# Wider batches for head picks, row maxima, sums and key projections, and a later value projection in the rotary stage

### Which function is being tuned?

```python
scores = jnp.einsum('bhql,bhkl->bhqk', q, k) / math.sqrt(HEAD)   # 16 heads, HEAD = 8
scores = jnp.where(mask, NEG_INF, scores)                        # causal layer only
ctx = jnp.einsum('bhqk,bhkl->bhql', jax.nn.softmax(scores, axis=-1), v)
...
NUM_HEADS, NUM_GROUPS, KEY_WIDTH = 16, 4, 64                      # grouped layer
# Wq: 128 x 1024, Wk and Wv: 128 x 256, Wpost: 1024 x 128
```

### What was edited?

In the width-8 stages `pick` takes all heads of a sequence in one call of 8 transposes, with a permutation matrix as the second operand; of each 128 columns written, 36 stay and the next transpose overwrites the rest. In the rotary stage the value projection goes from unit 1 to unit 3. In the grouped stage a pair is made of two heads of different key groups (`head_of`), so that each key is projected once, into one half of the partitions; row maxima, their placing and the sums go by four pairs, twice a sequence, and `both` has eight buffers. The diff, cut to its core (the same renumbering of waits and of the first sequences' order is left out):

```diff
@@ -559,7 +559,7 @@
     COLS = 32
-    MQ, MV, MP, MO, MN, MX = (1, 1, 3, 4, 5, 5) if causal else (1, 1, 4, 5, 7, 7)
+    MQ, MV, MP, MO, MN, MX = (1, 1, 3, 4, 5, 5) if causal else (1, 3, 4, 5, 7, 7)
     DI, DY, DF, PX, AK = (0, 2, 2, 3, 2) if causal else (3, 6, 5, 6, 4)
@@ -1252,17 +1252,19 @@
-            def pick(i, h):
-                pe.wait_ge(raw_ready, 4 * i + 2 * h + 2)
-                if h == 0 and i == 0:
+            def pick(i):
+                pe.wait_ge(raw_ready, 4 * i + 4)
+                if i == 0:
                     pe.wait_ge(g.loaded["shared"], 48)
-                if h == 0 and i >= 1:
+                if i >= 1:
                     pe.wait_ge(f_ready, i)
-                for j in (2 * pair(i, h), 2 * pair(i, h) + 1):
-                    for t in range(T):
+                for t in range(T):
+                    for j in range(NG):
                         o = (t * NH + HG * j) * DV
-                        last = mm(ps[:, 7, o:o + HG * DV], raw[:, j, t * P:(t + 1) * P], g.pick[:, :], start=True, stop=True)
-                return last
+                        last = nc.tensor.transpose(ps[:, 7, o:o + P], raw[:, j, t * P:(t + 1) * P], g.pick[:, :])
+                last.then_inc(picked, 1)
@@ -1299,7 +1301,6 @@
                     values_last(1)
-                    pick(i3, 0)
                 if u == 1 and ip in valid:
@@ -1310,6 +1311,7 @@
                         rotated(ip)
+                if u == MV and ip in valid:
                     for t in range(T):
@@ -1319,10 +1321,8 @@
                     row_maxima(i1, 0)
-                if u == MP - 1 and i3 in valid and i3 != LASTS:
-                    pick(i3, 0)
                 if u == MP and i3 in valid:
-                    pick(i3, 1).then_inc(picked, 1)
+                    pick(i3)
                 if ip in valid:
@@ -2586,7 +2586,12 @@
-GQA = [("wq", NH * D64), ("wk", NG * P), ("wv", NG * D64), ("wpost", NH * D64)]
+GQA = [("wq", NH * D64), ("wk", NG * D64), ("wv", NG * D64), ("wpost", NH * D64)]
+def head_of(pair, h):
+    return HG * (2 * (pair // HG) + h) + pair % HG
@@ -2614,19 +2619,19 @@
             for part in ("hi", "lo"):
-                K[part][k] = over.sb(f"k_{part}{k}", [P, NG, SEQ], F32R)
+                K[part][k] = over.sb(f"k_{part}{k}", [P, NG // 2, SEQ], F32R)
         V = [st.sb(f"V{k}", [P, T, NG, D64]) for k in range(3)]
         sum_cols = st.sb("sum_cols", [P, NG, COLS])
-        rowmax = [st.sb(f"rowmax{k}", [P, T, NG, 2, 2]) for k in range(2)]
-        mrow = [st.sb(f"mrow{k}", [HG, SEQ], F32R) for k in range(2)]
+        rowmax = [st.sb(f"rowmax{k}", [P, T, 2, 2, HG]) for k in range(2)]
+        mrow = [st.sb(f"mrow{k}", [2 * HG, SEQ], F32R) for k in range(2)]
         maxima = over.sb("maxima", [P, NG, 2, SEQ], F32R)
+        both = [over.sb(f"both{k}", [P, 2, SEQ]) for k in range(S)]
         over = Overlay(nc, "a2", w["offset"], w["gu_hi_bytes"])
...
         probs = [st.sb(f"probs{k}", [P, 2, T, SEQ]) for k in range(4)]
-        both = [st.sb(f"both{k}", [P, 2, SEQ]) for k in range(4)]
         recip = st.sb("recip", [P, SEQ])
...
@@ -2691,15 +2696,15 @@
         def _(sp):
-            def place(i, j):
-                sp.wait_ge(mrow_ready, NG * i + j + 1)
+            def place(i, b):
+                sp.wait_ge(mrow_ready, 2 * i + b + 1)
                 if i >= 1:
-                    sp.wait_ge(sT_ps, S * (i - 1) + 2 * j + 2)
+                    sp.wait_ge(sT_ps, S * (i - 1) + HG * (b + 1))
                 else:
...
                 for h in range(2):
-                    sp.dma_start(maxima[D64 * h:D64 * h + 1, j, :, :].bitcast(F32),
-                                 mrow[j % 2][2 * h:2 * h + 2, :].bitcast(F32)).then_inc(mrow_placed[j], 16)
+                    sp.dma_start(maxima[D64 * h:D64 * h + 1, 2 * b:2 * b + 2, :, :].bitcast(F32),
+                                 mrow[b][HG * h:HG * h + HG, :].bitcast(F32)).then_inc(mrow_placed[b], 16)
...
@@ -2765,10 +2768,10 @@
                 pool.wait_ge(exp_done, n + 1)
-                if n >= 4:
-                    pool.wait_ge(sums_ps, (n - 4) // 2 + 1)
+                if i >= 1:
+                    pool.wait_ge(sums_ps, 2 * (i - 1) + u // HG + 1)
                 p = probs[u % 4]
-                nc.gpsimd.tensor_tensor(both[u % 4][:, :, :], p[:, :, 0, :], p[:, :, 1, :], ALU.add).then_inc(both_ready, 1)
+                nc.gpsimd.tensor_tensor(both[u][:, :, :], p[:, :, 0, :], p[:, :, 1, :], ALU.add).then_inc(both_ready, 1)
...
@@ -3048,17 +3047,15 @@
-            def high_k(i, n):
-                act.wait_ge(k_ps, 2 * i + n + 1)
-                nc.scalar.activation(K["hi"][i % 3][:, 2 * n:2 * n + 2, :], halves(bank_k(i, n)), ACT.Copy).then_inc(k_hi, 1)
-            def row(i, j):
-                act.wait_ge(max_ps, NG * i + j + 1)
-                if j >= 2:
-                    act.wait_ge(mrow_placed[j - 2], 32 * (i + 1))
-                elif i >= 1:
-                    act.wait_ge(mrow_placed[j + 2], 32 * i)
-                nc.scalar.activation(mrow[j % 2][:, :], ps[0:HG, 0, 0:SEQ], ACT.Copy, scale=-1.0).then_inc(mrow_ready, 1)
+            def high_k(i):
+                act.wait_ge(k_ps, i + 1)
+                nc.scalar.activation(K["hi"][i % 3][:, :, :], halves(bank_k(i)), ACT.Copy).then_inc(k_hi, 1)
+            def row(i, b):
+                act.wait_ge(max_ps, 2 * i + b + 1)
+                if i >= 1:
+                    act.wait_ge(mrow_placed[b], 32 * i)
+                nc.scalar.activation(mrow[b][:, :], ps[0:2 * HG, 0, 0:SEQ], ACT.Copy, scale=-1.0).then_inc(mrow_ready, 1)
@@ -3075,7 +3072,7 @@
                     n = S * i + u - 4
-                    act.wait_ge(sums_ps, n // 2 + 1)
+                    act.wait_ge(both_ready, n + 1)
                     act.wait_ge(pv_ps, n + 1)
...
@@ -3250,13 +3241,13 @@
                             rows = slice(D64 * h, D64 * h + D64)
-                            last = mm(ps[:, 4 + h, kt * SEQ:(kt + 1) * SEQ], K[k_part][p][rows, j, keys],
+                            last = mm(ps[:, 4 + h, kt * SEQ:(kt + 1) * SEQ], K[k_part][p][rows, u // HG, keys],
                                       Q[q_part][p][rows, u, :], start=False, stop=k_part == "lo" and kt == T - 1)
...
-                j, b = u // 2, u % 4
+                m, b = u // HG, u % 4
                 pe.wait_ge(exp_done, S * i + u + 1)
@@ -3266,30 +3257,31 @@
                     for h in range(2):
-                        last = mm(ps[h * D64:(h + 1) * D64, 6, 0:SEQ], V[i % 3][:, kt, j, :], probs[b][:, h, kt, :],
+                        last = mm(ps[h * D64:(h + 1) * D64, 6, 0:SEQ], V[i % 3][:, kt, 2 * m + h, :], probs[b][:, h, kt, :],
                                   start=kt == 0, stop=kt == T - 1)
...
-            def sums(i, j):
-                if j == 0:
+            def sums(i, b):
+                if b == 0:
                     if i >= 1:
...
                     else:
-                        pe.wait_ge(k_lo, 4)
-                pe.wait_ge(both_ready, S * i + 2 * j + 2)
-                for h in range(2):
-                    for n in range(2):
-                        k = 2 * n + h
-                        last = mm(ps[k * COLS:(k + 1) * COLS, 7, 0:SEQ], sum_cols[:, j, :], both[(2 * j + n) % 4][:, h, :],
-                                  start=j == 0, stop=j == NG - 1)
+                        pe.wait_ge(k_lo, 2)
+                pe.wait_ge(both_ready, S * i + HG * (b + 1))
+                for j in (2 * b, 2 * b + 1):
+                    for h in range(2):
+                        for n in range(2):
+                            k = 2 * n + h
+                            last = mm(ps[k * COLS:(k + 1) * COLS, 7, 0:SEQ], sum_cols[:, j, :], both[2 * j + n][:, h, :],
+                                      start=j == 0, stop=j == NG - 1)
                 last.then_inc(sums_ps, 1)
-            def row_maxima(i, j):
-                pe.wait_ge(rowmax_ready, S * i + 2 * j + 2)
+            def row_maxima(i, b):
+                pe.wait_ge(rowmax_ready, S * i + HG * (b + 1))
                 for t in range(T):
-                    last = nc.tensor.transpose(ps[0:HG, 0, t * P:(t + 1) * P],
-                                               rowmax[i % 2][:, t, j, :, :].rearrange("p h n -> p (h n)"), g.ident[:, :])
+                    last = nc.tensor.transpose(ps[0:2 * HG, 0, t * P:(t + 1) * P],
+                                               rowmax[i % 2][:, t, b, :, :].rearrange("p h n -> p (h n)"), g.ident[:, :])
                 last.then_inc(max_ps, 1)
@@ -3299,10 +3291,9 @@
-            def project_k(i, n):
-                for h in range(2):
-                    o = 2 * n + h
-                    last = mm(ps[:, bank_k(i, n), h * SEQ:(h + 1) * SEQ], at["wk"][:, o * P:(o + 1) * P], yT[:, :],
+            def project_k(i):
+                for m in range(NG // 2):
+                    last = mm(ps[:, bank_k(i), m * SEQ:(m + 1) * SEQ], at["wk"][:, m * P:(m + 1) * P], yT[:, :],
```

(156 more changed lines are left out.)

### Where does the old version spend its time?

One profiled execution on the slowest core, in us unless ns is written; L12 is line 12 of the kernel. 1 busy time (PEld: TensorE's weight loads), 2 busy tenths in 40 slices (PEclk: granted clock), 3 DMA queues, 4 the chain that ended last, 5 costly groups with the idle time before them and its releaser, 6 DMA issues. The chain is left out here.

```text
span 1093.7 us, 24314 instructions
## 1 busy us (share of the span) xinstructions
PE 946.4 (87%) x8249; PEld 744.2 (68%) x8264; DVE 730.1 (67%) x2020; ACT 561.5 (51%) x1164; POOL 472.5 (43%) x528
## 2 busy tenths in 40 slices
PE   6999987867999399999879999999999967768990
PEld 5666666767998376666566667777666856768990
DVE  4677654545666577887577566766676778755664
ACT  2667762223665247787545554544545435225662
POOL 2355664444344522322364333343456432774443
PEclk9999997889999599999999999999999979988995
DMA  9221110021121312422120011101111720022214
GB/s 304 64 63 54 54 56 1 27 58 38 44 58 31 77 41 61 133 62 79 43 60 21 2 41 41 42 13 29 41 41 41 281 54 1 30 67 58 57 45 116
DMA packets 80754, 66.46 MB, mean 61 GB/s; under 512 B 6706, under 2 KB 73441, under 8 KB 80251
## 3 DMA queue, kind: packets, MB, share of 16 engines
q1 hardware_dynamic: 71899, 54.34, 17.6%
q0 software_dynamic: 4512, 8.47, 2.3%
q10 hardware_dynamic: 4224, 2.10, 0.8%
HBM read 38.76 MB, written 26.58 MB: 60 GB/s over the span
## 5 line engine op out<-in xcount | busy, mean ns | idle before, releaser
L822 DVE TENSOR_REDUCE a_rowmax<-a_banks 128x4 f32<-128x1024 f32 (+1 forms) x112 | 136.8, 1222 | 50.3 <-PE a_banks L1205 19.6
L2771 POOL TENSOR_TENSOR a_both<-a_probs 128x512 f32<-128x512 f32 x64 | 86.4, 1350 | 142.5 <-ACT a_probs L3080 142.4
L1024 ACT ACTIVATE a_probs<-a_banks 128x1024 f32<-128x1024 f32 x112 | 114.9, 1026 | 56.4 <-PE a_banks L1191 44.5
L1800 POOL DMA_INDIRECT acc<-m_result,m_yb x77 | 75.5, 980 | 105.7 <-DVE m_result L2119 58.9
L3080 ACT ACTIVATE a_probs<-a_banks 128x1024 f32<-128x1024 f32 x64 | 65.6, 1025 | 85.5 <-PE a_banks L3253 85.5
L1793 POOL DMA_INDIRECT rows<-m_yrow,m_idx x64 | 64.1, 1001 | 57.2 <-issue 22.6
L2929 DVE TENSOR_REDUCE a_rowmax<-a_banks 128x4 f32<-128x1024 f32 x64 | 77.7, 1219 | 13.1 <-PE a_banks L3226 13.1
L2262 ACT ACTIVATE m_gate<-m_banks 128x352 f32<-128x352 f32 (+1 forms) x93 | 42.9, 462 | 77.2 <-PE m_banks L2471 60.7
L3269 PE MATMUL a_banks<-a_probs,a_V 128*64 128x256 f32 x512 | 69.4, 392 | 0.0
L2497 PE MATMUL m_banks<-e_down,m_hT_hi 128*128 (+2 forms) x231 | 65.2, 350 | 0.6 <-DVE m_hT_lo L2102 0.6
L691 POOL TENSOR_SCALAR_AFFINE_SELECT a_probs<-a_probs 128x512 f32<-128x512 f32 (+1 forms) x48 | 37.9, 790 | 63.8 <-ACT a_probs L1024 63.7
(11 more groups left out here) (418 smaller groups left out, 2778.4 us busy)
## 6 DMA issues: line engine op xcount, KB each, us to landing
rows<-fill SPq DMA_DIRECT2D x16, 520.0 KB, 4.3
a_factor<-recip_rows SPq DMA_DIRECT2D x28, 256.0 KB, 4.6
rows<-fill SPq DMA_DIRECT2D x15, 455.0 KB, 4.0
m_yb<-rows SPq DMA_DIRECT2D x77, 65.0 KB
a_expert<-in_experts SPq DMA_DIRECT2D x16, 257.5 KB
e_gu_lo<-in_gu SPq DMA_DIRECT2D x1, 2736.0 KB
e_last_row<-in_last_rows SPq DMA_DIRECT2D x1, 2736.0 KB
e_gu_lo<-in_gu SPq DMA_DIRECT2D x1, 2464.0 KB, 12.3
```

Source lines behind the costliest of these rows:

```text
L822: nc.vector.reduce_max(o, src, AX).then_inc(rowmax_ready, 1)
L1024: nc.scalar.activation(probs[h][:, k, :, :], ps[:, 4:6, :], ACT.Exp, scale=SCALE).then_inc(exp_done, 1)
L1800: nc.gpsimd.indirect_dma_start(acc.rearrange("k n d -> (k n) d"), bass.IndirectOffsetOnAxis(yb[b % YB][:, P:P + 1].bitcast(U32), 0), resul ...
L2771: nc.gpsimd.tensor_tensor(both[u % 4][:, :, :], p[:, :, 0, :], p[:, :, 1, :], ALU.add).then_inc(both_ready, 1)
```

### What were the times without the change?

| | us |
|---|---|
| executions without the profiler (3), median | 1063.32 |
| lowest and highest of them | 1063.27 and 1073.59 |
| span of the profiled execution | 1093.7 |
| TensorE busy with matmuls | 946.4 (87%) |
| VectorE busy | 730.1 (67%) |
| ScalarE busy | 561.5 (51%) |
| GpSimd busy | 472.5 (43%) |

### What was predicted before the run?

It took TensorE as the bound: picks 11, key projections 8.5 and row-maximum transposes 6.1 us, together about 26, less 4 given back, make 22 us off, or 1041 us, range 1032 to 1053.

### Did it help?

Faster: a run takes 1.6% less time than it did.

The changed kernel takes 1048.28 us (1046.09 to 1050.08, four executions) where the kernel before takes 1064.68 us (1063.27 to 1073.59, four). The ratio is 0.9844 with a 95% interval of 0.9812 to 0.9876: 16.6 us off, between 13.2 and 20.0.

What follows compares the result with a forecast made beforehand.

Steps and rivals of the forecast that it cites:

- TensorE sets the pace in all three stages: Grouped, rotary and causal stages: removed matmul time comes off almost whole in the first two, in part in the causal.
- The picks, 11 us taken off: Causal and rotary stages: one transpose record replaces two records per pick, saving 6.4 to 16.6 us of TensorE, taken as 11.
- 4 deducted for hand-overs and the causal stage's idle time: Causal and rotary stages: 4 us given back for later picks, the value copy's new place and TensorE's idle time.
- The first hand-over named: Half the picks move one unit later; the reciprocal already waits for picks 11 times, 9.4 us; part of the 4 deducted.
- The later value projection as a cost of the rotary stage: Rotary stage: value copy now just ahead of the row-maximum transpose reusing its bank; part of the 4 us deducted.
- The grouped stage's 14.6 us: Grouped stage: TensorE time removed by halving key projections and row-maximum transposes, 14.6 us in all.
- 8.5 of the keys: Grouped stage: key projection halved, 8.5 of its 17.0 us of TensorE go.
- 6.1 of the row maxima: Grouped stage: row-maximum transposes halved, 6.1 of their 12.2 us of TensorE go.
- The way to the other side: Grouped stage rival: batches of four delay scores or sums 3 us a sequence, 24 us in eight; 1065 us; no own chance.

### Why was the prediction right about the gain, and where a term missed?

The prediction was 1041 us, 1032 to 1053; measured were 1048.28, a gain of 16.6 us where 22 were forecast. The main cause of the gain: TensorE paces the grouped stage, and matmul time taken out of its steady part comes off almost whole. With the grouped part alone the kernel gained 8.3 us, half of all. The other half came from the picks and the moved value projection together; in the steady slots (a slot is the work on one sequence, a unit one of its 6 or 8 parts) 44% (causal) and 60% (rotary) of what was taken off TensorE came off the time. How this half divides between the two stays open. With the grouped part and the picks but without the move the kernel took 1048.93 us, which gives the picks 6.6 us (from 1055.49) and the move 0.6. The steady slots give 0.45 us for each causal slot to the picks and 0.43 us for each rotary slot to the move, by estimate some 3 us each over seven slots. The whole times, uncertain by 3 us each, don't decide it.

- **TensorE sets the pace in all three stages, so what is removed comes off almost whole in the grouped and the rotary stage and in part in the causal one.** This held in the grouped stage: over four slots TensorE lost 5.93 us and the slots 5.4, and running each key projection twice, with all else as in the full change, made every slot 0.86 us and the kernel 7.3 us longer. In the causal stage it was in part, as forecast: 1.3 of 2.94 us over three slots. In the rotary stage it failed: 1.8 of 3.00 us over four slots. A TensorE busy for 95% of that stage hid a different limit, and the causal stage has it too. There the scores of some units wait until ScalarE's exponential and VectorE's row maximum have left the PSUM bank; rotary units that end in such a wait last 1.95 to 2.08 us. Idle transposes put into the waits that the change had opened (1.91 us of TensorE in three causal slots) cost nothing: 1046.69 us against 1048.28 without them.
- **The picks, 11 us taken off, 4 deducted for hand-overs and the causal stage's idle time.** The picks run as one record each, as forecast: 33.2 us fell to 17.7, 15.5 less, near the upper end of the forecast 6.4 to 16.6. What they and the value projection brought, 16.6 less 8.3 us, is near the 7 that were left of the term, but that is in part luck: more was taken off TensorE than counted, and about 7 us rather than 4 were given back. The first hand-over named, the reciprocal that follows the picks, wasn't the cost: it waited for them 10.2 us in all, 9.4 before, and the transposes that need its product (cx) 1.1, 0.8 before. What was given back is a wait where the first half of the picks had stood: 0.59 us for the exponential in a causal slot, and 0.34 us for the row maximum in a rotary slot, beside the value projection that now stands there.
- **The later value projection as a cost of the rotary stage.** It was the other way round, and this step failed. Unit 3, where half of the picks stood, lasted 2.08 us with them and 2.08 us without them. With the value projection back in unit 1 the rotary slot is 17.41 us, as long as before the change. Moved into the emptied unit it fills the wait, unit 1 gets shorter, and the slot falls to 16.97. The slots show this, and so does the stage: 191.6 us against 189.4 to 189.5 in three traces with the move. The whole kernel's time (1048.93 against 1048.28 us) doesn't resolve it.
- **The grouped stage's 14.6 us, 8.5 of the keys and 6.1 of the row maxima.** This is the term that was too large: 8.3 us measured (5.2 to 11.5). By traces the stage gained 6.4 us with the full change and 6.6 to 8.8 in three other kernels with the same grouped stage. The keys' 8.5 us were near: running them twice cost 7.3. The row maxima's 6.1 us were read from a group's busy time, which counts the tail of a matmul that runs under the next one. The rows below show it in the trace of before: a pair of transposes is busy for 0.38 us, and the next matmul starts 0.22 us after the pair's start (0.31 where scores follow).

```profile
644.96 0.38 PE L3291 MATMUL a_banks<-ident,a_rowmax 128*4 128x128 f32 x2
645.18 1.03 PE L3305 MATMUL a_banks<-a_yT,late_w_att 128*128 128x256 f32 x4
```

Row maxima and sums together gave about 0.50 us a slot (1.36 less the keys' 0.86). And the ends of the stage gained nothing: between the first scores of the first and of the last sequence 9.4 us were gained (223.3 to 213.9 us), but from the stage's start to the first scores, where keys are projected too, it took 16.9 us before and 16.7 to 18.0 in the four traces with the changed stage, and the last sequence's units took as long as before. Near the end of the trace of the full change TensorE also waited for a normalised row that VectorE had late:

```profile
802.29 0.44 PE L499 MATMUL a_banks<-ident,a_y_f 128*128 128x128 f32 x2 [1.74 <-DVE a_y_f L384]
```

With the same instructions there this wait was 1.15 us with the grouped part alone, 0.16 with the idle transposes and absent with the value projection put back, so it differs between executions and isn't the change's cost. Why the stage's start gained nothing stays open.

- **The way to the other side, batches of four that make the scores wait 3 us a sequence.** It didn't come. The steady grouped slots hold 0.13 us of TensorE idle each (0.53 over four), and the first unit, which now holds sixteen records of sums instead of eight, grew by 0.43 us.

The Trainium skill, Perfetto Trace Analysis, section "Identifying the Most-Contended Engine", says that matmul busy time is not a good measure of how close a kernel is to its roofline, because matmuls are pipelined. The trace agrees that they are: of the pair above the busy time is 0.38 us, and the next matmul starts after 0.22. The same page of the Trainium skill, section "Optimization Strategy", says that one gap repeating on the engine that should be full can mean too few buffers in SBUF or PSUM. The gap of 0.59 us repeats so in the causal slots, with the scores waiting for a bank that is still read; whether a second bank would close it wasn't tried.

### What carries over to other kernels?

Before counting a removed matmul as gained, look at the unit that it stands in: when the next instruction waits on another engine's loop, the matmul may be filling that wait, and taking it out opens it. Where a unit is emptied until that loop alone sets its length, move other work into it from a unit that is longer than its loop, as the value projection here; a few idle instructions put into the hole tell cheaply whether it is free. Count from start to start, not by a group's busy time, and count slots that have the work, not all slots.

### What did the runs show of the hardware?

A transpose of 128 by 128 32-bit values replaced a matmul of 36 columns at half the records: eight transposes are busy for 1.04 us in one batch, where eight records of the old form, four picks, took 1.08. The Trainium skill, Perfetto Trace Analysis, section "Transposes", asks that a logical transpose be done as a transpose and not as a standard matmul. A pick is such a transpose, with a choice of columns, and 33.2 us against 17.7 agree.

The end of the causal stage took 25.6 us in the trace of the full change and 21.7 us in that with the doubled keys, with the same instructions there. The windows over these stretches, first of the full change, then of the other, show what differed: a mean granted clock of 0.80 against 1.00, 10.2 us of the first at 1.2 in place of 2.4 GHz.

```profile
146.40:172.00 25.60, 21.99 (x217) 15.34 (x216) 8.83 (x23) 13.30 (x23) 14.93 (x20) 0.80 0.13 41
```

```profile
146.70:168.40 21.70, 17.86 (x219) 12.61 (x217) 8.90 (x23) 13.24 (x23) 15.03 (x20) 1.00 0.16 48
```

So stage lengths of single traces are uncertain by some 4 us here, more than the 1.9 us that the causal stage gained between the two traces; steady slots of kernels with the same stage agree within 0.05 us but for a few.
